# A layer's opening rearranged: two key projections among the warm-up matmuls, keys sent ahead of query rows, zero rows laid by two engines, statistics joined by one instruction

### What does this kernel compute?

```python
def layernorm(x): return (x - mean(x)) / sqrt(var(x) + 1e-5)

# x [16, 256, 128]; ctx_512 [16, 1601, 64]; 16 heads of 8 columns
def attention(x, ctx):
    q, k, v = heads(x @ Wq + bq), heads(x @ Wk + bk), heads(x @ Wv + bv)
    y = softmax(causal(q @ k.T * 8**-0.5)) @ v
    qc = heads(x @ Wcq + bcq)
    kc, vc = heads(ctx @ Wck + bck), heads(ctx @ Wcv + bcv)
    y = y + softmax(qc @ kc.T * 8**-0.5) @ vc
    return join_heads(y) @ Wp + bp

def ffn(x):                       # 8 experts of 128 -> 512 -> 128
    logits = silu(x @ rw1 + rb1) @ rw2 + rb2
    gates = softmax of the two largest logits, 0 for the others
    return sum(gates[e] * (silu(x @ w1[e] + b1[e]) @ w2[e] + b2[e]) for e in range(8))

x = x + tanh(g_xattn) * attention(layernorm(x), ctx_512)
x = x + tanh(g_ffn) * ffn(layernorm(x))
```

### Which lines change?

`join_stats` uses one `bn_aggr` per tile of 128 tokens, and one addition, where six small instructions stood. Twelve warm-up matmuls are left of 24, and behind them stand the first two context key projections, ahead of the transposes of the tokens; the third stands between the transposes and the query projection. ScalarE and VectorE evict in the new order. The zero rows of the context's tile are laid in two parts, by VectorE and GpSimd, and the weights `wc` are sent when their own rows are zeroed. SyncE sends the first half of the keys ahead of the query rows, and the two copies of the rounded query part before that of the remainder, each as soon as it is there. GpSimd's later memsets wait for the normalised tokens instead of the first key projection. Declarations of tiles and semaphores are left out below.

```diff
...
 LOWEST = -3.0e38
 DMA = 16
 EARLY = 12
-WARM_UP = 24
+WARM_UP = 12
 WARM_FROM, AHEAD, WARM_LAST = 28, 3, 3
 CROSS, SELF = 0, 1
 
 
-def join_stats(nc, dve, stats, joined, mean, var_eps, joined_1, joined_2, eps_done, count):
-
-    nc.vector.tensor_tensor(joined[:, :, 0:2], stats[:, :, 1:3], stats[:, :, 4:6], ALU.add)
-    nc.vector.tensor_tensor(joined[:, :, 2], stats[:, :, 1], stats[:, :, 4], ALU.subtract).then_inc(joined_1, 1)
-    dve.wait_ge(joined_1, count)
-    nc.vector.tensor_scalar(mean, joined[:, :, 0], 0.5, None, ALU.mult)
-    nc.vector.tensor_scalar(joined[:, :, 3], joined[:, :, 1], 1.0 / C, EPS, ALU.mult, ALU.add)
-    nc.vector.scalar_tensor_tensor(joined[:, :, 4], joined[:, :, 2], 0.25, joined[:, :, 2], ALU.mult,
-                                   ALU.mult).then_inc(joined_2, 1)
-    dve.wait_ge(joined_2, count)
-    nc.vector.tensor_tensor(var_eps, joined[:, :, 3], joined[:, :, 4], ALU.add).then_inc(eps_done, 1)
+def join_stats(nc, dve, stats, moments, var_eps, joined, eps_done, count):
+
+    for t in range(stats.shape[1]):
+        a = nc.vector.bn_aggr(moments[:, t, :], stats[:, t, :])
+    a.then_inc(joined, 1)
+    dve.wait_ge(joined, count)
+    nc.vector.tensor_scalar(var_eps, moments[:, :, 1], EPS, None, ALU.add).then_inc(eps_done, 1)
 
 
 def layer(nc, x, ctx_t, w, k_rows, gate_rows, out):
...
 
                 b, g = divmod(n, GROUPS)
                 rows = slice(g * GROUP * D, (g + 1) * GROUP * D)
-                for a, part in enumerate(QUERY_PARTS):
+                for a, part in sorted(enumerate(QUERY_PARTS), key=lambda row: row[1]):
+                    if done is cross_rows_in:
+                        sp.wait_ge(*((cq_hi, 1) if part == 0 else (cq_lo, 1)))
                     sp.dma_start(q_rows[a:P:4, kinds, :].bitcast(F32), q_parts[rows, b, part, kinds, :].bitcast(F32)).then_inc(done, DMA)
 
             def load_queries(n):
...
 
             sp.dma_start(x_in[:, :, :], x.rearrange("b (t p) c -> p (b t) c", p=P)).then_inc(x_loaded, DMA)
             sp.dma_start(wa[:, :], w["wa"]).then_inc(wa_in, DMA)
+            sp.wait_ge(rows_zeroed, 1)
+            sp.dma_start(wc[0:CK, :], w["wc"]).then_inc(wc_in, DMA)
             sp.wait_ge(rows_zeroed, 2)
-            sp.dma_start(wc[0:CK, :], w["wc"]).then_inc(wc_in, DMA)
+            sp.wait_ge(tail_zeroed, 1)
             sp.dma_start(ctx_in[0:CK, :], ctx_t[0]).then_inc(ctx_loaded[0], DMA)
             sp.dma_start(wb[:, :], w["wb"]).then_inc(wb_in, DMA)
             sp.dma_start(fb[:, :], w["fb"]).then_inc(fb_in, DMA)
             sp.wait_ge(ctx_zeroed, 1)
             sp.dma_start(ctx_of[1][0:CK, :], ctx_t[1]).then_inc(ctx_loaded[1], DMA)
-            sp.wait_ge(q_rows_zeroed, 1)
-            sp.wait_ge(cq_lo, 1)
-            load_query_rows(0, slice(CROSS, CROSS + 1), cross_rows_in)
             sp.wait_ge(ck_hi, HALF // 512)
             load_keys(0, slice(T, T + HALF), first_keys_in)
+            sp.wait_ge(q_rows_zeroed, 1)
+            load_query_rows(0, slice(CROSS, CROSS + 1), cross_rows_in)
             sp.wait_ge(ck_hi, NCK)
             load_keys(0, slice(T + HALF, KEYS), kx_in[0])
             sp.wait_ge(qk_lo, 1)
...
             pe.wait_ge(idents_zero, 3)
             for _ in range(WARM_UP):
                 pe.matmul(ps_m[:, :], mask_q[:, :], mask_q[:, :].unsqueeze(1).broadcast_to([P, 4, P]), start=True, stop=True)
+            pe.wait_ge(wc_in, DMA)
+            pe.wait_ge(ctx_loaded[0], DMA)
+            for n in range(2):
+                ck_job(0, n, *(s_bank + a_bank)[n])
             pe.wait_ge(idents_set, 2)
             pe.wait_ge(xn_done, 1)
             after_read("m", xnt_done, 1)
             for t in range(SUB):
                 mm = pe.transpose(ps_m[:, t * P:(t + 1) * P], xn[:, t, :], ident[:, :])
             mm.then_inc(xnt_ps, 1)
+            ck_job(0, 2, *s_bank[2])
             pe.wait_ge(xnt_done, 1)
             pe.wait_ge(wa_in, DMA)
             after_read(a_bank[1][0], cq_lo, 1)
             pe.matmul(a_bank[1][1], wcq, xn_t[:, :], start=True, stop=True).then_inc(cq_ps, 1)
-            pe.wait_ge(wc_in, DMA)
-            pe.wait_ge(ctx_loaded[0], DMA)
-            for n in range(NCK):
+            for n in range(3, NCK):
                 ck_job(0, n, *(s_bank + a_bank)[n])
             qk_job(0, *a_bank[2])
             pe.wait_ge(wb_in, DMA)
...
                 act.activation(gates_t, ps_t[0:E, :], ACT.Copy).then_inc(gates_t_done, 1)
 
             s_bank, a_bank = [ps_s[:, n, :] for n in range(BANKS)], [ps_a[:, n, :] for n in range(BANKS)]
+            for n in range(2):
+                ck(n, (s_bank + a_bank)[n])
             act.wait_ge(xnt_ps, 1)
             act.activation(xn_t[:, :], ps_m[:, :], ACT.Copy).then_inc(xnt_done, 1)
+            ck(2, s_bank[2])
             act.wait_ge(wa_in, DMA)
             act.wait_ge(cq_ps, 1)
             act.activation(q_parts[:, :, 0, CROSS, :], a_bank[1].rearrange("p (b n) -> p b n", n=T), ACT.Identity,
                            bias=bias[:, 2:3]).then_inc(cq_hi, 1)
-            for n in range(NCK):
+            for n in range(3, NCK):
                 ck(n, (s_bank + a_bank)[n])
             qk(a_bank[2])
             act.wait_ge(wb_in, DMA)
...
                     a = nc.vector.bn_stats(stats[:, t, :], x_new[:, t, :])
                 a.then_inc(rows_stats_done, 1)
                 dve.wait_ge(rows_stats_done, b + 1)
-                join_stats(nc, dve, stats[:, tiles, :], joined[:, tiles, :], mean[:, tiles], var_eps[:, tiles],
-                           rows_joined_1, rows_joined_2, rows_eps_done, b + 1)
+                join_stats(nc, dve, stats[:, tiles, :], moments[:, tiles, :], var_eps[:, tiles], rows_joined, rows_eps_done, b + 1)
 
             def scale_rows(b):
                 dve.wait_ge(rows_rstd_done, b + 1)
                 for g in range(GROUPS):
                     dve.wait_ge(kx_in[g], 3 * DMA)
                 for t in range(2 * b, 2 * b + 2):
-                    a = nc.vector.tensor_scalar(rows_n[:, t, :], x_new[:, t, :], mean[:, t:t + 1], rstd[:, t:t + 1],
+                    a = nc.vector.tensor_scalar(rows_n[:, t, :], x_new[:, t, :], moments[:, t, 0:1], rstd[:, t:t + 1],
                                                 ALU.subtract, ALU.mult)
                 a.then_inc(rows_n_done, 1)
 
...
 
             s_bank, a_bank = [ps_s[:, n, :] for n in range(BANKS)], [ps_a[:, n, :] for n in range(BANKS)]
             nc.vector.memset(wc[LAST_ROWS, :], 0.0).then_inc(rows_zeroed, 1)
-            nc.vector.memset(ctx_in[LAST_ROWS, :], 0.0).then_inc(rows_zeroed, 1)
+            nc.vector.memset(ctx_in[LAST_ROWS, 0:HALF], 0.0).then_inc(rows_zeroed, 1)
             nc.vector.memset(ps_y[:, :, :], 0.0).then_inc(y_zeroed, 1)
             nc.vector.memset(q_rows[:, :, :].bitcast(F32), 0.0).then_inc(q_rows_zeroed, 1)
             nc.vector.memset(shift[:, :].bitcast(F32), 0.0).then_inc(shift_zeroed, 1)
...
                 a = nc.vector.bn_stats(stats[:, t, :], x_in[:, t, :])
             a.then_inc(stats_done, 1)
             dve.wait_ge(stats_done, 1)
-            join_stats(nc, dve, stats[:, :, :], joined[:, :, :], mean[:, :], var_eps[:, :], joined_1, joined_2, eps_done, 1)
+            join_stats(nc, dve, stats[:, :, :], moments[:, :, :], var_eps[:, :], joined, eps_done, 1)
             dve.wait_ge(rstd_done, 1)
             for t in range(SUB):
-                a = nc.vector.tensor_scalar(xn[:, t, :], x_in[:, t, :], mean[:, t:t + 1], rstd[:, t:t + 1],
+                a = nc.vector.tensor_scalar(xn[:, t, :], x_in[:, t, :], moments[:, t, 0:1], rstd[:, t:t + 1],
                                             ALU.subtract, ALU.mult)
             a.then_inc(xn_done, 1)
+            for n in range(3):
+                ck(n, (s_bank + a_bank)[n])
             dve.wait_ge(wa_in, DMA)
             dve.wait_ge(cq_hi, 1)
             lo_part(q_parts[:, :, 1, CROSS, :], q_parts[:, :, 0, CROSS, :].bitcast(F32), a_bank[1].rearrange("p (b n) -> p b n", n=T),
                     bias[:, 2:3]).then_inc(cq_lo, 1)
-            for n in range(NCK):
+            for n in range(3, NCK):
                 ck(n, (s_bank + a_bank)[n])
             dve.wait_ge(head_mask_set, 3)
             dve.wait_ge(cross_rows_in, 3 * DMA)
...
                 nc.gpsimd.memset(m[:, :], 0.0).then_inc(idents_zero, 1)
             nc.gpsimd.memset(mask_q[:, :], 0.0).then_inc(idents_zero, 1)
             pool.wait_ge(idents_zero, 3)
+            nc.gpsimd.memset(ctx_in[LAST_ROWS, HALF:TC], 0.0).then_inc(tail_zeroed, 1)
+            pool.wait_ge(tail_zeroed, 1)
             for m in (ident, ident_b):
                 nc.gpsimd.affine_select(out=m[:, :], in_=m[:, :], compare_op=ALU.not_equal, fill=1.0, base=0,
                                         pattern=[[-1, P]], channel_multiplier=1).then_inc(idents_set, 1)
...
             pool.wait_ge(half_set, 1)
             pool.wait_ge(eps_done, 1)
```

(10 more changed lines are left out.)

### Where does the old version spend its time?

One profiled execution on the slowest core, in us unless ns is written; L12 is line 12 of the kernel. 1 busy time (PEld: TensorE's weight loads), 2 busy tenths in 40 slices (PEclk: granted clock), 3 DMA queues, 4 the chain that ended last, 5 costly groups with the idle time before them and its releaser, 6 DMA issues.

```text
span 270.6 us, 5400 instructions; the slowest of 8 cores (269.8 to 270.6 us)
## 1 busy us (share of the span) xinstructions
PE 262.2 (97%) x1993; PEld 184.3 (68%) x1993; DVE 207.6 (77%) x569; ACT 186.9 (69%) x370; POOL 120.1 (44%) x131
## 2 busy tenths in 40 slices
PE   7889989999999999999999999999999999999994
PEld 2478866676667766777676766766554799888882
DVE  6269999999978997997997899987210247657996
ACT  1265415676857867786686685798899768988880
POOL 7197379824912931850780642650240151002440
PEclk9999999999999999999999999999999999999999
DMA  5545757904005104202401600300320000072001
GB/s 131 115 104 107 158 115 166 183 16 116 1 2 159 65 0 140 84 4 75 152 0 26 198 2 1 90 0 0 91 80 0 2 0 0 5 201 110 1 2 39
DMA packets 8837, 18.56 MB, mean 69 GB/s; under 512 B 1791, under 2 KB 4576, under 8 KB 8810
## 3 DMA queue, kind: packets, MB, share of 16 engines
q1 hardware_dynamic: 8810, 18.21, 26.6%
HBM read 11.07 MB, written 2.18 MB: 49 GB/s over the span
## 4 chain that ended last, share of the span: by engine, by line
PE 90%; DVE 6%; issue 1%; ACT 1%; POOL 1%; DVEq 0%; POOLq 0%
PE ps_s L533 20%; PE ps_y L614 18%; PE ps_a L581 13%; PE ps_m L581 4%; DVE max_x L1095 4%; PE ps_a L719 3%; PE ps_m L786 3%; PE ps_a L723 3%; PE ps_a L720 3%; PE ps_s L752 2%; PE ps_s L749 2%; PE ps_s L750 2%; PE ps_s L671 2%; PE ps_a L587 2%; PE ps_y L617 1%
## 5 line engine op out<-in xcount | busy, mean ns | idle before, releaser
L1095 DVE TENSOR_REDUCE max_x<-ps_a 128x1 f32<-128x400 f32 (+1 forms) x190 | 99.7, 565 | 9.3 <-PE ps_a L581 8.8
L926 ACT ACTIVATE probs<-ps_s 128x512 f32<-128x512 f32 x154 | 81.7, 608 | 16.3 <-PE ps_s L533 15.8
L533 PE MATMUL ps_s<-q,kx 128*128 128x512 f32 x223 | 84.9, 412 | 0.0
L581 PE MATMUL ps_a<-kx,q 128*128 128x400 f32 (+1 forms) x190 | 65.8, 375 | 2.1 <-issue 1.9
L1400 POOL TENSOR_SCALAR q<-q_rows,head_mask 128x512 fp32r<-128x512 f32 (+1 forms) x32 | 47.0, 1489 | 10.2 <-DMA q_rows<-q_parts 10.2
L533 PEld LDWEIGHTS ps_s<-q,kx 128*128 128x128 f32 x223 | 41.6, 190 | 10.0 <-ACT probs L926 3.5
L581 PEld LDWEIGHTS ps_a<-kx,q 128*128 128x128 f32 x190 | 35.5, 188 | 13.5 <-issue 5.8
L926 ACT ACTIVATE k_parts<-ps_s 128x512 f32<-128x512 f32 x69 | 37.2, 607 | 5.1 <-PE ps_s L533 5.0
L1095 DVE TENSOR_REDUCE max_x<-ps_m 128x1 f32<-128x400 f32 (+1 forms) x66 | 37.3, 566 | 4.0 <-PE ps_m L581 3.6
L614 PE MATMUL ps_y<-probs,v 128*9 128x256 f32 (+1 forms) x576 | 37.6, 380 | 0.0
L1411 POOL TENSOR_SCALAR_AFFINE_SELECT probs<-probs 128x512 f32<-128x512 f32 x11 | 7.1, 662 | 58.0 <-ACT probs L926 58.0
(11 more groups left out here) (214 smaller groups left out, 411.4 us busy)
## 6 DMA issues: line engine op xcount, KB each, us to landing
ctx_in<-in_ffn_w SPq DMA_DIRECT2D x8, 512.0 KB, 4.1
kx<-k_rows SPq DMA_DIRECT2D x12, 232.1 KB, 3.3
kx<-k_parts SPq DMA_DIRECT2D x9, 232.1 KB, 4.5
k_rows<-up_lo SPq DMA_DIRECT2D x3, 512.0 KB, 9.4
q_rows<-q_parts SPq DMA_DIRECT2D x21, 64.0 KB, 2.5
q<-gate_rows SPq DMA_DIRECT2D x2, 512.0 KB, 6.7
probs<-gate_rows SPq DMA_DIRECT2D x2, 512.0 KB, 8.3
q<-shift_t SPq DMA_DIRECT2D x8, 64.0 KB
```

Of the source, the lines that this page charges most:

```text
L533: pe.matmul(out, chunk, rows, start=True, stop=True).then_inc(scores_ready, 1)
L581: mm = pe.matmul(out[:, 0:width], q_n[:, i, CROSS, qt * P:(qt + 1) * P], kx[:, g, k0:k0 + width], start=True, stop=True)
L926: act.activation(out, score_banks[score_bank(number)].rearrange("p (i n) -> p i n", n=width), ACT.Exp, scale=SCALE).then_inc(exp_done, 1)
L1095: nc.vector.tensor_reduce(out, src, AX_X, ALU.max).then_inc(unit_reduced, 1)
```

### How fast was the old version?

| what | value |
|---|---|
| time, median of 3 runs | 273.07 us (272.37 to 274.1) |
| profiled execution, its own time | 272.31 us |
| span in the profile | 270.6 us (slowest of 8 cores; 269.8 the shortest) |
| TensorE (PE) busy | 262.2 us, 97% |
| VectorE (DVE) busy | 207.6 us, 77% |
| ScalarE (ACT) busy | 186.9 us, 69% |
| GpSimd (POOL) busy | 120.1 us, 44% |
| chain that ended last | PE 90%, DVE 6% |
| chain from 28.22 to 39.83 us | DVE almost alone, max_x L1095 |

### Did it help?

The edit cost 1.9% of the run time.

The changed kernel takes 278.42 us (median of 4 runs, 277.14 to 278.64) against 273.0 us before: ratio 1.019, 95% interval 1.0168 to 1.0213. The profiled execution took 278.31 us, with a span of 276.1 us on its slowest core. Busy times hardly moved (PE 263.3 us, DVE 209.6 us), so time was lost in waiting and pace, not in work.

What follows compares the result with a forecast made beforehand. Taken as the bound: the moment VectorE begins the first group's maxima, 19.88 us, forecast 2.6 us earlier. With 0.1 to 0.2 us from shorter statistics, the sum was 2.5 us off 273.07: 270.6 us, range 269.0 to 272.6 us.

Steps and rivals of the forecast that it cites:

- What bounds the opening: Opening: VectorE's start on the first group's maxima, at 19.88 us before, sets the end; forecast near 17.3 us, 2.6 us earlier.
- The context has landed when twelve warm-up matmuls end: Opening, TensorE: warm-up ends near 6.5 us, two key projections near 8.7 us if the context has landed.
- the way to the other side: Opening: late context, TensorE idles and stays slow, transposes and projections cost some 4 us, 274.5 us; slower by over 1%: 0.05.
- Query rows 1.5 us earlier: Opening, SyncE's copies: issued about 0.9 us earlier, another 0.6 us from sending the remainder's copy third.
- Keys did stop being the gate: Opening, before the first reduction: keys need only two key projections, go out near 9.5 us and stop being the gate.
- Spreads of 2.1 us: Opening, VectorE: spreading the query rows from about 15.2 us takes 2.1 us, so the first reduction stands near 17.3 us.
- Shorter statistics give 0.1 to 0.2 us: Statistics of the tokens: the shorter form saves 0.1 to 0.2 us.
- Nothing was forecast for the rest of the kernel: After the opening: no separate term; self rows and later memsets move forward some 2 us, so most should last.

### Why was the prediction wrong?

The forecast was 270.6 us, 2.4 us less than before; the kernel took 278.42 us. **The main cause** is that the transposes and the query projection now stand behind key projections whose context lands only at 9.2 to 10.2 us, and that TensorE, out of warm-up matmuls since 6.1 us (median), does this work at half its clock. VectorE therefore begins to spread the query rows (to copy them, masked, into one tile for each head) at 20.61 us instead of 16.20 us, and the maxima of the first group at 23.98 us instead of 19.25 us (medians of the eight cores). Of the 4.4 us ahead of the spreads, 2.5 us go away with 24 warm-up matmuls, and the kernel takes 276.5 us in place of 278.42 us; the other 1.9 us go away when the order of before is put back as well, and the kernel takes 273.82 us. What was to pay for the order is lost as well: sending the keys first should shorten the stretch from the first spread to the first maximum, but it takes 3.37 us, before 3.05 us, since GpSimd's memsets stretch the spreads. With the memsets moved it takes 1.07 us, and the kernel gains 1.7 to 2.4 us. The addresses of the later tiles add about 1 us in the expert stage. With 24 warm-up matmuls, the memsets moved, the old addresses and the new order kept, the ratio to the kernel before is 0.9998 (0.9978 to 1.0018).

- **What bounds the opening: right.** The forecast took the moment at which VectorE begins the first group's maxima as the date that counts. It was delayed by 4.7 us, and ScalarE's activations stand 4.3 to 4.1 us behind from 60 us until 221 us.
- **The context has landed when twelve warm-up matmuls end: wrong, and the step that failed first.** The forecast laid the two key projections behind the warm-up, to end near 8.7 us. On the slowest core the warm-up ended at 5.83 us, and TensorE stood still until 9.36 us. The context's request went out 0.9 us earlier and landed no earlier: 9.22 to 10.22 us, before 8.66 to 10.44 us. The DMA engines are 87% to 98% busy from 6 to 10 us in both kernels, which would explain it; no run tests that. Before, the transposes and the query projection stood ahead of the context's wait and hid it.
- **The clock: foreseen as the way to the other side, but priced as unlikely and taken for the whole of it.** After TensorE had run out of work its granted clock fell to 0.50, which is the 1.2 GHz level, until about 15 us. The forecast gave slower by over 1% a chance of 0.05, though no row that it used showed when the context lands. Its price for this case, 274.5 us, was 4 us too low, since the clock is only one part of the loss: with 24 warm-up matmuls in the changed kernel the clock stays at 1.00 and the time is 276.5 us; with the old order and 12 warm-ups the clock falls as well, and the time is 275.53 us against 273.82 us with 24. The Trainium skill, on the page "TensorE: Matmul & The Clock Gate", Part 1, has the throttled state as the default, lifted by activity and coming back with idleness; the trace agrees, with 1.00 falling to 0.50 after TensorE ran out of work.
- **Query rows 1.5 us earlier: wrong in sign.** Keys did stop being the gate, as forecast, and went out from 13.77 us instead of 15.51 us. But every step to the query rows stands behind the first two key projections now, and they went out at 17.17 us instead of 13.58 us. The forecast's own step was loose too: it had the query projection end 0.7 us earlier and the rows 0.9 us earlier, and no row gives the 0.2 us between.
- **Spreads of 2.1 us, taken over from the old trace: wrong, and it cost the whole gain of the keys.** They took 3.46 us. One of them lasted 1.81 us, from 20.62 to 22.43 us, while GpSimd's memset of a key tile ran from 20.62 to 22.30 us. With the memsets moved into GpSimd's idle time all four take 1.14 us, and the kernel 276.53 us. So 2.08 us was itself a stretched value, with GpSimd's subtractions beside it; before, this was hidden, as the keys landed later still. With the order of before and 12 warm-up matmuls the spreads took 1.14 us too, and the stretch to the first maximum stayed at 3.03 us. The Trainium skill, on the page "SBUF — State Buffer", section "Who interferes with whom", says that a `tensor_scalar` of VectorE may use the port pair that it shares with GpSimd and that the later of the two then waits for the whole instruction; the 1.81 us agree roughly: this spread ends 0.13 us behind the memset, though it takes 0.34 us alone, so the two still overlap a little by these records.
- **Shorter statistics give 0.1 to 0.2 us: nothing came of it.** The joining took 0.38 us, but the addition behind it 1.06 us instead of 0.17, under GpSimd's memset from 4.60 to 6.25 us. GpSimd, which computes the reciprocal root of the variance, was itself busy until then, as it now zeroes a part of the context's tile first. The root started at 6.43 us, before at 6.35 us.
- **Nothing was forecast for the rest of the kernel: wrong by about 1 us.** The smaller statistics tiles moved later tiles by 80 bytes of each partition. Matmuls of the expert stage started 0.234 us apart instead of 0.227. One unused tile of 20 floats brought 0.227 back, and the median went from 278.42 to 277.36 us; the intervals of these two overlap, and the cause rests on the distance of the starts.

What stays open: which rule of the address sets the pace was not tried, only that 80 bytes matter. The new order is neutral within 0.2% once its memsets stand elsewhere and the warm-ups are 24: by the medians of the traces the spreads then begin 1.8 us later than before, and the stretch behind them is 2.0 us shorter. Keys sent first, without key projections ahead of the transposes, were not run. The order of before with the memsets moved was not run.

### What carries over to other kernels?

Before work is put behind a transfer, look up when that transfer lands, not when it is sent: here, with busy DMA engines, a request sent 0.9 us earlier brought nothing, and what had stood ahead of the wait was what hid it and kept the clock up. When a chain moves in time, look at what the engines beside it do at its new place; a VectorE `tensor_scalar` and a GpSimd memset that never met before can then meet, and VectorE loses the time. When one gate is taken out of a chain, measure what stood hidden behind it. After a change of a tile's size, compare the mean duration of matmuls that were not touched.

### What did the runs show of the hardware?

- Four `tensor_scalar` of 128x256 from SBUF to SBUF took 1.14 us alone, 2.08 us beside GpSimd's subtractions and 3.46 us beside its memsets, the same on all eight cores within 0.03 us. GpSimd's memset of 128x1857 took 1.68 us beside them and 1.65 us without them.
- Matmuls of 512 columns have a mean of 389 ns or 396 ns, and starts 0.227 or 0.234 us apart, by the place of the tiles of their moving operands, 80 bytes apart in the partition; the clock is 1.00 in both.
- The granted clock is shown as 1.00 from the first matmul on, while the first warm-up matmuls start 0.43 us apart and later ones 0.21 us. For the start of a kernel the distance of the starts tells more than that column.
